# Scaling the normalised chunks on VectorE in two halves, in consecutive units

### What is the reference?

```python
# x: (8, 1024, 512), 16 heads of 32, causal
def reference(x, w_in, w_out, gates, ...):
    n = layernorm(x)
    q, k, v = split(n @ w_in.T)                 # over 3 x 16 heads
    scores = where(causal, q @ k.T / sqrt(32), -inf)
    x = x + (softmax(scores) @ v) @ w_out.T
    y = layernorm(x)
    for t in range(8):                          # the batch index is the scan's time
        f, i = sigmoid(y[t] @ wf.T + c @ uf.T + bf), sigmoid(y[t] @ wi.T + c @ ui.T + bi)
        c = f * c + i * tanh(y[t] @ wc.T + c @ uc.T + bc)
    return x + tanh(y @ wo.T + c @ uo.T + bo)
```

### What does the change do?

A chunk of batches 2 to 7 is scaled in two instructions of 128x512, the first three units behind the centering, the second four units behind it. Its high part comes five units behind the centering and not four, its remainder six and not five. The fourth chunk of batches 3 to 7 begins a unit earlier, as do all four chunks of batch 2, and the load into a freed buffer is put seven units behind the start of the chunk that had it, not six. Batch 1 is still scaled in one instruction each.

```diff
-STATS_AT, MOMENTS_OUT_AT, MOMENTS_IN_AT, CHUNKS_AT = (-9, -8, -1, 0), 2, 6, (12, 15, 22, 28)
-LOAD_FIRST_AT, LOAD_AFTER = (2, 4), 6
-CHUNK_STAGES = ((0, "center"), (3, "scale"), (4, "chunk_high"), (5, "remainder"))
-
-THIRD_STATS_AT, THIRD_LATER, THIRD_CHUNKS_AT = (6, 7, 11, 12), 10, (19, 21, 27, 29)
+STATS_AT, MOMENTS_OUT_AT, MOMENTS_IN_AT, CHUNKS_AT = (-9, -8, -1, 0), 2, 6, (12, 15, 22, 27)
+LOAD_FIRST_AT, LOAD_AFTER = (2, 4), 7
+CHUNK_STAGES = ((0, "center"), (3, "scale", 0), (4, "scale", 1), (5, "chunk_high"), (6, "remainder"))
+
+THIRD_STATS_AT, THIRD_LATER, THIRD_CHUNKS_AT = (6, 7, 11, 12), 10, (18, 20, 26, 28)
...
-            for after, stage in CHUNK_STAGES:
-                put(start + first + after, stage, b, e)
+            for after, stage, *half in CHUNK_STAGES:
+                put(start + first + after, stage, b, e, *half)
...
-            def scale_chunk(b, e):
+            def scale_chunk(b, e, half=None):
...
-                nc.vector.tensor_tensor(chunk_at(b, e), chunk_at(b, e), moments_v[:, 1], ALU.mult).then_inc(scaled, 1)
+                some = slice(0, T) if half is None else slice(half * HALF, (half + 1) * HALF)
+                chunk = chunk_at(b, e)[:, some]
+                product = nc.vector.tensor_tensor(chunk, chunk, moments_v[:, 1, some], ALU.mult)
+                if half != 0:
+                    product.then_inc(scaled, 1)
```

### Where does the old version spend its time?

The page is one execution under the profiler, slowest core; times in us unless marked ns, Lnnn a source line. Parts: engine busy times, 40 slices in busy tenths (PEclk is TensorE's granted clock), DMA queues, the critical chain, the costliest instruction groups (busy, mean ns, idle before and its releaser), DMA issues.

```text
span 807.3 us, 21274 instructions; the slowest of 8 cores (797.9 to 807.3 us)
## 1 busy us (share of the span) xinstructions
PE 739.4 (92%) x8327; PEld 470.5 (58%) x8327; DVE 539.6 (67%) x1249; ACT 462.3 (57%) x947; POOL 384.1 (48%) x371
## 2 busy tenths in 40 slices
PE   7997798889999989989998999999999989999991
PEld 3453454455455556545654555565555589999990
DVE  5889867757885978598678859765564534443447
ACT  3735566556665757677666657776765652322223
POOL 5148447756783864487567838743333420000002
PEclk9999899999999999999999999999999999999997
DMA  8754467663666465657756474545864410300002
GB/s 251 249 142 138 143 158 192 179 205 101 214 178 190 124 184 158 196 149 225 227 146 206 138 201 137 158 130 160 259 188 116 154 71 29 119 2 3 3 2 105
DMA packets 74659, 119.73 MB, mean 148 GB/s; under 512 B 26176, under 2 KB 37440, under 8 KB 72512
## 3 DMA queue, kind: packets, MB, share of 16 engines
q1 hardware_dynamic: 67072, 110.10, 45.8%
q10 hardware_dynamic: 7488, 8.27, 4.1%
HBM read 75.28 MB, written 14.74 MB: 111 GB/s over the span
## 4 chain that ended last, share of the span: by engine, by line
PE 58%; DVE 15%; ACT 6%; issue 6%; POOL 6%; DMA 4%; ACTq 3%; SPq 2%; DVEq 0%; POOLq 0%
PE ps L854 45%; PE ps L1020 4%; DVE xt L1538 4%; PE ps L1000 3%; ACTq L1223 2%; PE ps L971 2%; SPq L719 2%; POOL pt L1404 2%; POOL xn L1397 2%; POOL xt L1387 1%; PE ps L965 1%; DVE kstage L1557 1%; ACT p L1205 1%; DVE unmaxed L1584 1%; DMA v<-in_w_att 1%
## 5 line engine op out<-in xcount | busy, mean ns | idle before, releaser
L1404 POOL TENSOR_TENSOR pt<-p,pt 128x512 f16<-128x512 f32 (+7 forms) x256 | 214.7, 845 | 218.6 <-ACT p L1205 217.9
L854 PE MATMUL ps<-xn,w_in 128*128 128x512 f16 (+1 forms) x1152 | 209.0, 327 | 2.6 <-DVE v L1562 2.2
L854 PE MATMUL ps<-w_in,xn 128*128 128x512 f16 x768 | 187.1, 382 | 2.0 <-POOL xn L1397 2.0
L1202 ACT ACTIVATE pt<-ps,exp_scale 128x512 f16<-128x512 f32 (+7 forms) x256 | 128.3, 501 | 61.7 <-PE ps L1002 56.5
L1205 ACT ACTIVATE p<-ps,exp_scale 128x512 f32<-128x512 f32 (+7 forms) x256 | 129.4, 505 | 11.4 <-POOL pt L1404 11.3
L854 PEld LDWEIGHTS ps<-xn,w_in 128*128 128x128 f16 x1152 | 87.5, 98 | 80.3 <-issue 12.3
L1588 DVE CUSTOM_DVE_ANT_0 unmaxed<-ps,mask_q,mx_from 128x512 bf16<-128x512 f32 x128 | 93.4, 748 | 50.3 <-PE ps L971 49.2
L1020 PEld LDWEIGHTS ps<-v,pt 128*128 128x128 f16 x2048 | 94.2, 98 | 51.5 <-issue 5.5
L854 PEld LDWEIGHTS ps<-w_in,xn 128*128 128x128 f16 x768 | 73.0, 98 | 77.4 <-issue 2.6
L1020 PE MATMUL ps<-v,pt 128*128 128x65 f16 x2048 | 105.0, 194 | 4.0 <-POOL pt L1404 2.2
L1000 PE MATMUL ps<-qs,ks 128*128 128x128 f16 (+7 forms) x1024 | 78.1, 196 | 8.8 <-ACT qs L1188 5.0
(11 more groups left out here) (141 smaller groups left out, 990.0 us busy)
## 6 DMA issues: line engine op xcount, KB each, us to landing
ks<-kstage SPq DMA_DIRECT2D x264, 64.0 KB, 2.1
piece<-in_w_ff SPq DMA_DIRECT2D x64, 256.0 KB, 4.5
xt<-in_x_t SPq DMA_DIRECT2D x26, 512.0 KB, 4.7
xs<-in_x_nat SPq DMA_DIRECT2D x24, 512.0 KB, 5.9
ff_dram<-piece_parts SPq DMA_DIRECT2D x32, 256.0 KB, 4.1
ks<-kstage ACTq DMA_DIRECT2D x120, 64.0 KB, 2.2
moments<-moments_dram SPq DMA_DIRECT2D x7, 1024.0 KB, 7.4
pt<-in_x_nat SPq DMA_DIRECT2D x8, 512.0 KB, 10.5
```

The lines of the kernel that those rows point to most:

```text
L854: last = nc.tensor.matmul(out, lhs(x, e), rhs(y, e), start=start and e == 0 and k == 0, stop=stop and e == EC - 1 and k == len(PASSES) - 1 ...
L1202: nc.scalar.activation(pt_v[:, u, 0, :, u * OWN:NQ], bank, ACT.Exp, scale=exp_scale[:, 0:1])
L1404: nc.gpsimd.tensor_tensor(pt_v[:, u, 1, :, u * OWN:NQ], p32[:, count % 2, :, 0:NQ - u * OWN], pt_v[:, u, 0, :, u * OWN:NQ], ALU.subtract). ...
```

### How long did it take before?

| | before |
|---|---|
| time, median of 3 runs | 811.63 us (811.07 to 825.21) |
| profiled execution | 809.13 us, span of its slowest core 807.3 us |
| TensorE busy | 739.4 us (92%) |
| VectorE busy | 539.6 us (67%), 1249 instructions |
| ScalarE busy | 462.3 us (57%) |
| GpSimd busy | 384.1 us (48%) |
| granted TensorE clock, mean of the cores | 0.980 to 0.986 |

### What was expected?

The prediction took TensorE to bound the kernel where the change acts. From 811.6 us it took off 4 for shorter waits and added 3 for the third batch, 810.6 us; it predicted 810.5 us, within 805 and 816 eight times in ten.

### Faster or slower?

Slower: a run takes 2.5% more time than it did.

The change made the kernel slower: 831.15 us (median of 4 runs, 830.24 to 833.28) against 811.56 us for the kernel before in the same runs, a ratio of 1.0254 with a 95% interval of 1.0236 to 1.0273, about 20 us.

A forecast was written before the change was run, and what follows sets the result against it.

The forecast's parts named there:

- In the later batches a load has three units or more before its centering, enough for a landing of about 5 us.: Chunk loads of the later batches: three units or more before centering would cover a landing of about 5 us.
- A half should hold VectorE for some 0.6 to 1.7 us ... I take a quarter to a third as won, 3.5 to 4.5 us.: Scalings on VectorE, later batches: shorter halves would win 3.5 to 4.5 us of TensorE's 13.8 us of waits.
- The second instruction: Additional scaling instructions on VectorE, 24 chunks of six batches: some 24 x 0.1 us, hidden.
- the waits that were to shrink: TensorE's waits for VectorE's row maxima, among them 0.90, 0.55 and 0.50 us in the stretch of the scaling at 350.12.
- The charge for the third batch, 2 to 4 us: Third batch, chunks a unit earlier with loads unmoved: up to 2.1 us on each of about three waits, TensorE charged 2 to 4.
- the slack of the probabilities: Third batch: slack that would take most of the up to 2.1 us added to each of about three waits.
- The strongest way to the other side: Third batch: longer GpSimd waits delay probability remainders and TensorE in full, nothing won at maxima, 818 us; slower by over 2%: 0.03.

### Why was the prediction wrong?

The forecast was no change, 810.5 us within 805 and 816; the kernel took 831.15 us. The main cause is that in batches 3 to 7 the load of the third chunk moved behind eight key transfers in SyncE's queue, and that the scaling still began three units behind a centering that was now late. With this load put back and all else as changed the kernel took 817.6 and 820.0 us, so it accounts for 10 to 14 of the 20 us; with the load left late but both halves of the scaling in the fourth unit behind the centering it took 818.7 us. In the kernel before, with nothing else changed, the late load cost 16 to 17 us (826.3 and 827.9 us), so the costs overlap and do not add up. The rest, some 8 us, is the loss of the third batch, below.

- **"In the later batches a load has three units or more before its centering, enough for a landing of about 5 us."** This is the step that failed. It counted units in the list and took the load as issued when its unit begins. SyncE issues in the order of the list, and from the unit before to this one the load changes sides with the eight key transfers of `keys_low`, which wait for VectorE's low part (ended at 214.85 us) and then take 6.6 us to issue. The load went out at 221.54 us where GpSimd was ready for the chunk at 222.65 us, and its centering waited 4.12 us. The landing was sized well, as the chunk was there 5.2 us after its issue. Over batches 3 to 7 such waits are 13.9 us on this core and 9.0 to 13.9 us on the eight cores, 0 before. Those of before that look alike all lie in the third batch.
- **What a late centering costs.** I followed a late GpSimd only to its own remainders of the probabilities. It goes on in two ways: ScalarE waited 35.2 us for those remainders (11.3 us before), and VectorE waited 20.8 us for centerings (5.8 us before) with row maxima behind them in its order, so that TensorE's waits for the maxima rose from 11.3 to 17.9 us. That second way is the larger one: with the late loads kept and whole scalings in the fourth unit, VectorE waited 2.8 us and the median core span was 805.9 us; with whole scalings in the third it waited 15.7 us and the span was 826.8 us. In the trace VectorE stood idle for 4.29 us, until 229.15 us, before a scaling that waited, and the maxima behind it began at 230.44 us, though TensorE had finished their scores at 226.12 us. The Trainium skill, page "Perfetto Trace Analysis", section "Tensor Engine Instruction (MATMUL, LD_WEIGHTS)", has VectorE, ScalarE and GpSimd as strict FIFO, that is, each takes its instructions in order only; the trace agrees.
- **"A half should hold VectorE for some 0.6 to 1.7 us ... I take a quarter to a third as won, 3.5 to 4.5 us."** The size was wrong, and the gain was not there. Halves took 0.67 to 2.85 us. In the trace before, a whole scaling at 342.83 us took 3.38 us beside a centering that ended at 345.12 us, and in the trace after a half at 203.05 us took 2.84 us beside one that ended at 205.34 us. They ended 1.09 and 0.55 us after the centering, about as long as each takes alone (1.2 and 0.67 us). First the trace before, then the trace after:

```profile
342.56 2.56 POOL L1387 TENSOR_TENSOR xt<-xt,moments 128x1024 f32<-128x1024 f32 x1
342.83 3.38 DVE L1538 TENSOR_TENSOR xt<-xt,moments 128x1024 f32<-128x1024 f32 x1
```

```profile
202.78 2.56 POOL L1387 TENSOR_TENSOR xt<-xt,moments 128x1024 f32<-128x1024 f32 x1
203.05 2.84 DVE L1540 TENSOR_TENSOR xt<-xt,moments 128x512 f32<-128x512 f32 x1
```

  What is waited for does not shrink with the instruction, and two halves can meet two instructions of GpSimd. By the Trainium skill, page "SBUF — State Buffer", section "SBUF: two separate sides", a VectorE operation with two SBUF inputs and a GpSimd operation that reads SBUF exclude each other for a whole instruction; these rows agree. The second instruction was priced at 0.1 us a chunk, hidden; with two halves put in the unit of the whole one and nothing else moved, they held VectorE for 2.8 us in the mean where the whole scaling took 2.2 us, and the kernel took 1.0071 of before. With halves in consecutive units, early loads and an untouched third batch it took 1.0026, with 13.1 us of waits for the maxima against 11.3 us. One of the waits that were to shrink was also read wrongly: that of 0.90 us ended at 349.64 us, before the scaling of 350.12 us began, and the scaling ahead of it was the one of 342.83 us.
- **The charge for the third batch, 2 to 4 us.** For its earlier start alone it was right: 1.0046, 3.7 us. The high parts and remainders a unit later got no price at all, and with them it was too small. With the loads of the later batches put back, the changed kernel still lost some 8 us (11.4 us of median core span), where the same with an untouched third batch lost 2.1 us (4.4 us of core span). In the changed kernel the fourth chunk of that batch is issued at 154.03 us, behind eight key transfers as before, but its centering comes a unit earlier and waited 5.87 us (3.62 us before). The prediction had each wait grow by up to 2.1 us, most of it hidden in the slack of the probabilities. Its unit of 2.1 us was short, as 32 units took 72.1 to 79.8 us before while chunks were normalised, 2.3 to 2.5 us each. This wait grew by 2.25 us and was not hidden: it held GpSimd, then ScalarE, then the first scores of the next group, for which TensorE waited 6.8 us (1.4 us before), as the chain shows:

```profile
154.03 4.24 DMA xt<-in_x_t
...
158.34 2.34 POOL xt L1387
160.68 0.52 POOL pt L1404
...
161.43 1.05 ACT xn L1151
...
162.50 0.60 ACT qs L1188
...
163.15 0.61 PE ps L1000 x4
...
163.81 2.56 PE ps L854 x6
...
167.14 1.29 PE ps L854 x6
```

  The halves are not what makes this wait. On cores 0 to 3 it was 6.3 to 7.6 us with whole scalings in the fourth unit and 3.7 to 6.2 us with whole ones in the third, the third batch otherwise as changed, 1.1 to 4.9 us with the earlier start alone, and 0.6 to 1.4 us with halves in the later batches and an untouched third batch.
- **The clock, which I left out.** While TensorE waited 6.8 us the granted clock fell to the level of 1.2 GHz, and it was still there when the work came: 0.51 in 160 to 165 us, and six products took 2.56 us at 163.81 us and as many of the same shape 1.29 us at 167.14 us. Before, the clock was 1.00 in these stretches. Shorter waits were followed by it too: after the waits of 1.91 and 0.73 us that ended at 229.43 and 231.18 us it was 0.67 in 230 to 235 us. Over 100 to 560 us its mean was 1.00 before and 0.98 in the changed kernel, so that by an estimate from these means TensorE was at half speed for some 18 us. That fits the 6.4 us by which its busy time rose with the same matmuls; no run shows the two apart.

```profile
160.00:165.00 5.00, 1.85 (x9) 1.03 (x10) 4.29 (x7) 3.00 (x5) 2.29 (x4) 0.51 0.15 23
...
230.00:235.00 5.00, 4.16 (x27) 2.20 (x28) 4.14 (x11) 4.06 (x10) 5.00 (x5) 0.67 0.70 268
```

- The strongest way to the other side, the third batch's waits counted in full, 818 us, had the right batch and engine for one part, and it missed that the same would happen in the five batches after it.

What stays open: how the third batch's loss divides between its later high parts and its later remainders, and whether a whole scaling at four units with early loads beats the kernel before; neither was run. The traces hint that it may. From the 33rd to the 97th product of L971, four batches, the kernel with whole scalings in the fourth unit took 288.4 to 289.3 us on its six undisturbed cores although its loads were late, and the kernel before 289.8 to 295.2 us on its eight; what it lost, it lost ahead of that, while the third batch was normalised.

### What carries over to other kernels?

A step moved by one slot in a list can change sides with a long block in another engine's queue, so before such a move is called free, write down what stands ahead of it in each in-order queue and what that block waits for and takes to issue (here eight transfers, 6.6 us, against a load that was needed 1.1 us after it went out). A stage that is allowed to be late has to be followed to every engine that waits for it in program order, as it is the unrelated work behind that wait, here the row maxima, that costs the time. Splitting an instruction that is slow because it shares a resource did not shorten the wait for that resource here: two halves in the place of the whole scaling cost 5.8 us.

### What did the runs show of the hardware that was not expected?

- A VectorE product of 128x512 in float32 took 0.67 us alone and up to 2.85 us beside a GpSimd operation of 128x1024; one of 128x1024 took 1.2 us alone and up to 3.4 us beside it. Twice as many instructions of half the size raised the sum from 2.2 to 2.8 us a chunk.
- The granted clock fell during a single wait of TensorE of 6 to 7 us in a kernel that is busy for 90% of its span, and the work behind the wait began at half speed (0.50 to 0.51 over the 5 us in which the wait ended), in the changed kernel and in three of its variants on core 2. Such a wait costs more than its own length: six products behind it took 2.56 us and not 1.29 us.
